# Moving one transfer of the residual within SyncE's loop order, in a decoder layer on one core

## The chip, the cores and the metric

The kernel runs on one core of a Trainium2 chip. The metric is the device time of one execution in microseconds (us), as the median of several runs. The engines are TensorE (PE; its weight loads are PEld), VectorE (DVE), ScalarE (ACT), GpSimd (POOL) and SyncE (SP), which here issues every DMA.

## The reference

One decoder layer over 16 batches of 256 tokens by 256 channels, in float32: self-attention, cross-attention over 256 context tokens by 128 channels with 16 heads, and a gated feed-forward block that mixes each token with the one before it. Cut to what matters:

```python
x = x + self_attention(layernorm(x))            # softmax over the queries, one head of 256
x = x + cross_attention(layernorm(x), ctx, ctx) # 16 heads of 16, ends in concat @ Wo + bo
h = layernorm(x); h_prev = shift_by_one_token(h)
x = x + sigmoid((mu_r*h + (1-mu_r)*h_prev) @ W_r) * (relu((mu_k*h + (1-mu_k)*h_prev) @ W_k)**2 @ W_v)
```

The transfer that the change moves carries the residual of the second sum: the x that `concat @ Wo` is added to, with `bo` already in it.

## The kernel before, in words

**Work and stages.** A batch is one unit of work, 256 tokens as two tiles of 128 partitions. It goes through the layer in stages, and some six batches are under way at once, each in another stage. The order of the work on each engine is written out by hand: a table FILL for the start, a table ORDER for the loop, a table DRAIN for the end (lines 47 to 217). An entry such as `res_late@3` in ORDER means: in the pass that starts batch k, do this step for batch k minus 3. The loop (`run`, line 401) covers batches 8 to 15 in four rounds of two passes, so ORDER is gone through eight times. Engines meet only at semaphores, and every engine takes its list strictly in order: a step that waits holds up all that stands behind it on that engine.

**SyncE's pass.** SP waits for a step's semaphores, issues its DMA and goes on; it does not wait for the transfer. In a pass, near its end, stand in this order: `rec_write1` (L551, the reciprocals of the softmax denominators to DRAM), `rec_read0` (L558, back as OR), `val_read1` (L544), `rows` (L516, the row maxima mxT of batch k-3 into QX), `q_zero` (L494), `rec_read1` (L558), `res_late` (L511), `q_stack0` and `q_stack1` (L485, three DMAs each, the queries QS of batch k-2 into QX), `store` (L564, the finished batch k-5 to the output). Then the next pass begins with `load_c` (L448) and `o_write0` (L525).

**The stacks of queries.** `q_stack` moves the high and low halves of the queries into the 128 rows of QX. TensorE's `max0` (L995, the first of the 16 products from which row maxima are taken) waits for all six DMAs, in `max_product` (line 975): `pe.wait_ge(q_stacked, 6 * 16 * (b + 1))`. In TensorE's order `weigh0` (L1022, outb<-E,VX) stands before `max0`, and `head8` (L1007) behind it.

**The residual.** GpSimd's `res_bias` (line 649, L653) writes x1b, the result of self-attention with `bo` added. `res_late` copies x1b to a second buffer, x1b_late, 256 KB from SBUF to SBUF:

```python
def move_residual(b, n):
    ready, used = counts(b + 1, tail_uses("proj", b - 2))
    sp.wait_ge(x1b_ready, ready)
    if some(used):
        sp.wait_ge(tail_taken, used)
    sp.dma_start(x1b_late[n][:, :, :], x1b[n][:, :, :]).then_inc(late_moved[n], 16)
```

Two steps wait for the copy: VectorE's `projected` (`take_proj`, line 1184, L1189), which adds x1b_late to the projected heads, and `res_bias` two batches later, which writes the same x1b buffer again. VectorE's `projected@4` of a pass takes the batch whose `res_late@3` was in SP's pass before. `store` (line 560) waits for `y_ready`, which GpSimd's `last_sum` gives (L698, ff<-x,ff).

Of the kernel before, what the change touches and what calls it, by code (L numbers as in the profile page):

```python
# [150 lines left out]
ORDER = {  # L151
    "sync": """
        load_c@1 o_write0@4 load_x@0 den_read0@4 val_read0@4 o_write1@4 k_stack1@2 rec_write0@4 den_read1@4
        k_stack0@2 rec_write1@4 rec_read0@4 val_read1@4 rows@3 q_zero@2 rec_read1@4 res_late@3 q_stack0@2
        q_stack1@2 store@5""",
    "gpsimd": """
        step@5 mix_lo0@5 mix_lo1@5 rstd2@2 act_sq@5 act_lo@5 divide0@4 last_sum@5 divide1@4 cat_lo0@4 cat_lo1@4
        res_bias@2 values@2 rstd1@0 rstd3@4 v_lo@1""",
# [1126 lines left out]
```

## Time and profile before

| what | value |
|---|---|
| median of 3 runs | 617.0 us (616.92 to 620.15) |
| the profiled execution, its own time | 612.25 us |
| span of that execution | 610.5 us |
| PE busy | 537.2 us, 88% |
| DVE / ACT / POOL busy | 421.0 us, 69% / 337.4 us, 55% / 275.4 us, 45% |
| DMA engines busy | 48.7% of 16 engines' span |
| granted TensorE clock, mean | 0.979 |

The busy shares say that TensorE has the most work, but also that it stands still for some 12% of the span. In the loop a pass takes about 33 us. Times inside the execution are counted from the start of the span. A DMA has two times: the one in which SP issues it, and the one from its issue to its landing, when its semaphore is full and a waiting engine can go on. The chain of waits follows the execution back from its last instruction: what lies on it sets the end.

### The profile page before, as it was taken

To read this page: it belongs to the slowest core of one execution; us is meant where nothing else is said; L and a number is where in the kernel's file an instruction comes from. 1 tells how busy PE (TensorE), PEld (TensorE's weight loads), DVE (VectorE), ACT (ScalarE), POOL (GpSimd) and SP (SyncE) were. 2 spreads that over 40 slices of the span, in tenths; PEclk is the share of its full clock that TensorE was granted. 3 is DMA by queue.
4 is the path that set the end of the run, shared out by engine and by line. 5 is a ranking of instruction groups with operands and counts; after the bars stand their busy time and mean duration, and the time that the engine had idled before them with its cause. 6 is when DMAs were issued, how large, how long until landed. Compare 5 with 4: busy or idle time off the path is not lost.

```text
span 610.5 us, 13557 instructions
## 1 busy us (share of the span) xinstructions
PE 537.2 (88%) x4327; PEld 445.3 (73%) x4327; DVE 421.0 (69%) x923; ACT 337.4 (55%) x684; POOL 275.4 (45%) x320
## 2 busy tenths in 40 slices
PE   6398997999899898979898989989898899798996
PEld 6385766787778677777777778777778686576785
DVE  4178685968877595969686886959594969573230
ACT  3251465757484656666574838485665657454511
POOL 5036113445444536453553535363645554425353
PEclk9699999999999899999999999999998999999999
DMA  4546636372737456463736465565656463611300
GB/s 123 103 89 105 89 80 124 90 129 69 150 59 171 68 115 124 104 136 87 123 80 134 73 128 106 110 126 97 122 107 121 109 98 85 117 43 58 96 23 18
DMA packets 74473, 60.88 MB, mean 100 GB/s; under 512 B 16032, under 2 KB 72384, under 8 KB 74432
## 3 DMA queue, kind: packets, MB, share of 16 engines
q1 hardware_dynamic: 74432, 60.36, 48.7%
q8 instruction: 23, 0.38, 0.3%
q14 instruction: 18, 0.15, 0.1%
HBM read 17.57 MB, written 12.85 MB: 50 GB/s over the span
## 4 chain that ended last, share of the span: by engine, by line
PE 44%; DMA 18%; DVE 14%; SPq 10%; issue 7%; POOL 4%; ACT 3%; POOLq 0%; DVEq 0%; ACTq 0%
PE work L890 11%; PE tailb L890 8%; PE score L1007 7%; PE max L995 6%; PE outb L1022 6%; DVE mx L1174 6%; DMA hden<-o_dram 4%; DMA QX<-QS 3%; DMA QX<-mxT 3%; DMA o_dram<-OU 3%; SPq L485 3%; PE work L898 2%; DMA cin<-in_ctx 2%; DMA OR<-r_dram 2%; DVE h L1122 2%
## 5 line engine op out<-in xcount | busy, mean ns | idle before, releaser
L1174 DVE TENSOR_REDUCE mx<-max 128x2 f32<-128x512 f32 x256 | 167.0, 682 | 14.3 <-PE max L995 12.2
L789 ACT ACTIVATE E<-score 128x512 f32<-128x512 f32 x256 | 144.7, 597 | 45.1 <-PE score L1007 42.0
L995 PE MATMUL max<-KX,QX 128*128 128x512 f32 x256 | 103.8, 441 | 12.1 <-DVE mx L1174 4.3
L1007 PE MATMUL score<-QX,KX 128*128 128x256 f32 x512 | 97.3, 294 | 18.6 <-DMA QX<-mxT 12.4
L1007 PEld LDWEIGHTS score<-QX,KX 128*128 128x128 f32 x512 | 78.0, 191 | 32.7 <-ACT E L789 13.3
L995 PEld LDWEIGHTS max<-KX,QX 128*128 128x128 f32 x256 | 45.5, 189 | 40.7 <-DVE mx L1174 23.7
L1022 PE MATMUL outb<-E,VX 128*32 128x256 f32 x1024 | 66.8, 387 | 0.0
L664 POOL TENSOR_TENSOR OD<-OD,OR 128x256 f32<-128x256 f32 x32 | 23.4, 732 | 70.9 <-DMA OR<-r_dram 46.5
L688 POOL TENSOR_TENSOR step<-act 128x512 f32<-128x512 f32 x16 | 16.6, 1041 | 63.1 <-ACT act L821 63.1
L1022 PEld LDWEIGHTS outb<-E,VX 128*32 128x32 f32 x1024 | 27.8, 110 | 23.2 <-issue 5.2
L1144 DVE TENSOR_REDUCE nmax<-work 128x2 f32<-128x512 f32 x15 | 10.4, 691 | 45.8 <-PE work L890 45.8
L638 POOL TENSOR_TENSOR V<-v_full,V 128x512 fp32r<-128x512 f32 x16 | 20.5, 1283 | 43.3 <-ACT V L775 35.0
L681 POOL TENSOR_TENSOR XR<-mixr,XR 128x512 fp32r<-128x512 f32 x16 | 20.8, 1297 | 34.4 <-ACT XR L812 20.1
L633 POOL TENSOR_TENSOR rs<-ve,half 128x2 f32<-128x2 f32 x48 | 33.3, 695 | 3.8
L1122 DVE SCALAR_TENSOR_TENSOR h<-x,mv,rs 128x256 f32<-128x256 f32 x64 | 31.3, 529 | 5.3 <-POOL rs L633 4.9
L1189 DVE TENSOR_TENSOR x<-tailb,x1b_late 128x512 f32<-128x512 f32 x16 | 11.1, 692 | 31.5 <-PE tailb L890 31.5
L673 POOL TENSOR_TENSOR step<-h3T 128x512 f32<-128x512 f32 x16 | 16.7, 1041 | 32.2 <-ACT h3T L807 32.2
L631 POOL TENSOR_TENSOR ve<-mv,eps 128x2 f32<-128x2 f32 x48 | 9.3, 194 | 46.9 <-DVE mv L1115 46.8
L890 PE MATMUL tailb<-w_wvf,KA 128*128 128x256 f32 x192 | 26.6, 288 | 2.6 <-POOL KA L693 2.6
L890 PE MATMUL tailb<-w_wo,catT 128*128 128x256 f32 x192 | 27.9, 298 | 1.1 <-POOL catT L668 1.1
L796 ACT ACTIVATE OU<-outb 128x512 f32<-128x512 f32 x32 | 19.2, 599 | 16.5 <-PE outb L1022 16.5
L681 POOL TENSOR_TENSOR XK<-act,XK 128x512 fp32r<-128x512 f32 x16 | 20.5, 1279 | 16.1 <-ACT XK L812 16.1
(159 smaller groups left out, 1177.6 us busy)
## 6 DMA issues: line engine op xcount, KB each, us to landing
KX<-KS SPq DMA_DIRECT2D x96, 128.0 KB, 4.1
QX<-QS SPq DMA_DIRECT2D x96, 128.0 KB, 4.7
o_dram<-OU SPq DMA_DIRECT2D x32, 256.0 KB, 2.2
xin<-in_x SPq DMA_DIRECT2D x16, 256.0 KB, 2.8
x1b_late<-x1b SPq DMA_DIRECT2D x16, 256.0 KB, 3.3
OD<-o_dram SPq DMA_DIRECT2D x32, 128.0 KB
OR<-r_dram SPq DMA_DIRECT2D x32, 128.0 KB
out<-ff SPq DMA_DIRECT2D x16, 256.0 KB, 4.1
```

The costliest lines, as they stand in the source:

```text
L633: pool.tensor_tensor(ln["rs"][:, :], ln["ve"][:, :], half[:, :], ALU.pow).then_inc(ln["s_rs"], 1)
L638: pool.tensor_tensor(parts[:, 1, :, :], full[:, :, :], parts[:, 0, :, :].bitcast(F32), ALU.subtract).then_inc(done, 1)
L664: pool.tensor_tensor(OD[:, t, :], OD[:, t, :], OR[:, t, :], ALU.mult).then_inc(cat_ready[t], 1)
L681: pool.tensor_tensor(parts[:, 1, :, :], full[:, :, :], parts[:, 0, :, :].bitcast(F32), ALU.subtract).then_inc(mix_lo[n], 1)
L789: act_e.activation(E[:, h % PB, :], scoreb[h % 2][:, :], ACT.Exp, scale=HEAD_SCALE).then_inc(exp_done, 1)
L796: act_e.activation(OU[:, 2 * t:2 * t + 2, :], outb[:, :].rearrange("p (g q) -> p g q", g=2), ACT.Copy)\
L890: ins = pe.matmul(dst, lhs[:, a, k, cols_l], rhs[:, b, k, cols_r], start=(k == 0 and i == 0), stop=(k == tiles - 1 and i == 2))
L995: ins = pe.matmul(max_bank(name)[:, :], QX[n][:, i, tile(t)], KX[n][:, i:H:HB, :], start=True, stop=True)
L1007: ins = pe.matmul(scoreb[h % 2][:, T * t:T * (t + 1)], KX[n][:, h, tile(t)], QX[n][:, h % HB, :], start=True, stop=True)
L1022: ins = pe.matmul(outb[VW * j:VW * (j + 1), T * (g % 2):T * (g % 2 + 1)], VX[n][:, t, h, :], E[:, h % PB, T * t:T * (t + 1)], start=(t == ...
L1122: ins = dve.scalar_tensor_tensor(out=ln["h"][:, t, :], in0=src[:, t, :], scalar=ln["mv"][:, t, 0:1], in1=ln["rs"][:, t:t + 1].to_broadcast ...
L1174: dve.tensor_reduce(mx[:, t, i:H:HB], max_bank(name)[:, :].rearrange("p (h k) -> p h k", h=2), AX.X, ALU.max).then_inc(max_taken, 1)
```

## The change

In SyncE's ORDER table `res_late@3` moves from in front of `q_stack0@2` to behind `store@5`, which makes it the last step of the pass. Nothing else changes: FILL, DRAIN, the other engines' tables and every wait are the same.

```diff
     "sync": """
         load_c@1 o_write0@4 load_x@0 den_read0@4 val_read0@4 o_write1@4 k_stack1@2 rec_write0@4 den_read1@4
-        k_stack0@2 rec_write1@4 rec_read0@4 val_read1@4 rows@3 q_zero@2 rec_read1@4 res_late@3 q_stack0@2
-        q_stack1@2 store@5""",
+        k_stack0@2 rec_write1@4 rec_read0@4 val_read1@4 rows@3 q_zero@2 rec_read1@4 q_stack0@2 q_stack1@2
+        store@5 res_late@3""",
```

In the instructions of SP, in the first of the two passes that the loop's body holds, this stood there before (L429 and the rows marked ISA are waits and address arithmetic; a DMA row gives destination, source and shape):

```order
L516 DMA QX<-mxT 2x8x256
L494 DMA QX<-KX 2x8x256
L429 ISA
L558 DMA OR<-r_dram 128x1x256
L429 ISA
L511 DMA x1b_late<-x1b 128x512
L429 ISA
L485 DMA QX<-QS 16x8x256 x3
```

And this stands there now, in the same place of SP's list, down to the start of the next pass:

```order
L558 DMA OR<-r_dram 128x1x256
L429 ISA
L485 DMA QX<-QS 16x8x256 x3
L429 ISA
L485 DMA QX<-QS 16x8x256 x3
L564 ISA
L564 DMA out<-ff 128x2x256
L429 ISA
L511 DMA x1b_late<-x1b 128x512
L429 ISA
L448 ISA
L448 DMA cin<-in_ctx 128x2x128
```

The six DMAs of the queries follow directly on the second OR; the residual stands between the store and the next pass's load of the context. The second pass of the body ends the loop; the piece of the difference there, on SP:

```order
 L564 ISA
 L564 DMA out<-ff 128x2x256
+L429 ISA
+L511 DMA x1b_late<-x1b 128x512
 L405 REGISTER_ALU
 L405 COMPARE_AND_BRANCH
```

There the residual is the last thing issued ahead of the loop's branch. No instruction is added or removed, and the other four engines' lists are the same row for row.

## Rows read from the trace of the kernel before

**Rows 1.** The chain of waits, part of one pass: start, us, what.

```profile
331.51 0.54 SPq L511
...
332.29 0.61 SPq L485
...
335.60 5.36 DMA QX<-QS
...
341.28 0.50 PE max L995
```

**Rows 2.** Timeline of SP, end of one pass: start, us, line, DMA, count.

```profile
296.06 0.57 SPq L516 DMA_DIRECT2D QX<-mxT  x1
...
297.46 0.63 SPq L558 DMA_DIRECT2D OR<-r_dram  x1
298.39 0.55 SPq L511 DMA_DIRECT2D x1b_late<-x1b  x1
299.18 4.10 SPq L485 DMA_DIRECT2D QX<-QS  x6
303.55 0.41 SPq L564 DMA_DIRECT2D out<-ff  x1
304.35 0.40 SPq L448 DMA_DIRECT2D cin<-in_ctx  x1
311.18 0.36 SPq L525 DMA_DIRECT2D o_dram<-OU  x1
```

**Rows 3.** Timeline of PE, `max0` of the eight loop passes; brackets: idle before, releaser.

```profile
240.88 0.70 PE L995 MATMUL max<-KX,QX 128*128 128x512 f32 x2 [0.59 <-issue]
...
274.88 0.49 PE L995 MATMUL max<-KX,QX 128*128 128x512 f32 x1 [1.09 <-DMA QX<-QS]
...
307.85 0.50 PE L995 MATMUL max<-KX,QX 128*128 128x512 f32 x1 [0.86 <-DMA QX<-QS]
...
341.28 0.50 PE L995 MATMUL max<-KX,QX 128*128 128x512 f32 x1 [0.58 <-DMA QX<-QS]
...
374.04 0.49 PE L995 MATMUL max<-KX,QX 128*128 128x512 f32 x1 [0.83 <-DMA QX<-QS]
...
406.77 0.50 PE L995 MATMUL max<-KX,QX 128*128 128x512 f32 x1 [0.32 <-DMA QX<-QS]
...
439.61 0.49 PE L995 MATMUL max<-KX,QX 128*128 128x512 f32 x1 [0.28 <-DMA QX<-QS]
...
473.79 0.50 PE L995 MATMUL max<-KX,QX 128*128 128x512 f32 x1
```

**Rows 4.** Timeline of all engines, same pass as rows 2: DVE and POOL steps.

```profile
294.49 0.85 DVE L1137 SCALAR_TENSOR_TENSOR QS<-work,bq_c,QS 128x256 fp32r<-128x256 f32 x2
...
298.17 1.27 POOL L698 TENSOR_TENSOR ff<-x,ff 128x512 f32<-128x512 f32 x1
...
305.02 0.69 DVE L1189 TENSOR_TENSOR x<-tailb,x1b_late 128x512 f32<-128x512 f32 x1 [0.73 <-PE tailb L890]
```

**Rows 5.** Query stacks of DRAIN (no residual just ahead): issue ns, starts, landing.

```profile
L485 SPq DMA_DIRECT2D QX<-QS x6: 551/600/616, 496.4 to 499.7; - x6
DMA to landing us min/median/max: 4.1/4.9/5.2
```

**Rows 6.** Query stacks of a FILL pass (no residual just ahead): same columns.

```profile
L485 SPq DMA_DIRECT2D QX<-QS x6: 549/608/618, 195.7 to 198.9; - x6
DMA to landing us min/median/max: 4.5/5.3/6.1
```

**Rows 7.** Line L511, all 16 copies of the residual: issue to landing.

```profile
DMA to landing us min/median/max: 2.3/3.3/4.6
```

**Rows 8.** Timeline of SP, `rows` of three other passes.

```profile
329.21 0.57 SPq L516 DMA_DIRECT2D QX<-mxT  x1
...
428.07 0.56 SPq L516 DMA_DIRECT2D QX<-mxT  x1
...
461.04 0.57 SPq L516 DMA_DIRECT2D QX<-mxT  x1
```

**Rows 9.** The page's DMA queues: packets, MB, share of 16 engines.

```profile
q1 hardware_dynamic: 74432, 60.36, 48.7%
```

## The prediction

> **What bounds the kernel now.** I read four views in this order. The page first: TensorE is busy for 88% of the span, so the question is what it waits for in a loop pass. Then the chain of waits: in a middle pass it runs down SP's list one DMA after the other, through the issue of the residual, through the six DMAs of the queries, through the landing of the last of them, to TensorE's `max0` [rows 1]. The reader is to see that the residual's 0.54 us stand *on* that chain although nobody waits for the residual there: the chain only passes through it because SP issues in order. Third, SP's own timeline: the second OR at 297.46, the residual at 298.39, the queries from 299.18, with no pause for a semaphore between them [rows 2]. The queries themselves had been ready since 294.49 + 0.85 = 295.3 [rows 4], so in this stretch SP's issuing, not the data, sets when they leave. Last, TensorE at `max0` in all eight passes: in six it stands idle until the queries land, in one (the first) it is idle and the profile names no releaser, in the last it doesn't wait [rows 3]. The waits are 0.59, 1.09, 0.86, 0.58, 0.83, 0.32 and 0.28 us, together 4.55. I count the unnamed one too: it stands at the same matmul in the same place of the pass. 4.55 us is all that earlier queries can give back at this place.
>
> **The change part by part.** *Taken from in front of the queries:* one DMA issue. From the residual's start to the first query DMA it is 299.18 - 298.39 = 0.79 us, and 332.29 - 331.51 = 0.78 in the next pass [rows 1, 2]. So the six query DMAs leave 0.79 us sooner in each of eight passes.
>
> *Do they also land 0.79 sooner?* That needs the distance from the first issue to the last landing to stay. With the residual just ahead it is 335.60 + 5.36 - 332.29 = 8.67 us in one pass; in the pass of rows 2 the landing can be read off TensorE only, which starts at 307.85, 8.67 after the first issue as well [rows 1 to 3], some 0.3 of it the start-up that rows 1 show between landing (340.96) and matmul (341.28), so 8.35. Without the residual just ahead it is 499.7 + 5.2 - 496.4 = 8.5 us in DRAIN [rows 5] and 198.9 + 6.1 - 195.7 = 9.3 in a crowded FILL pass [rows 6]. The mean with the residual is 8.5. So the distance neither shrinks by the residual's absence nor, by the nearest row (DRAIN), grows. I take it as unchanged: landing 0.79 sooner. The bounds are nothing gained (9.3, which would add 0.8 and eat the 0.79) and the whole wait gone.
>
> The Trainium skill, page "DMA: Bandwidth & Descriptors", section "Queues, rings and completion order", says that each DMA engine takes the descriptors of a queue in ring order. By that the residual's 256 KB, which spread over the same engines ahead of the queries, delay them by their transfer too, so that all of the 4.55 us would go. No distance above bears this out: rows 5 and 6 have none shorter than those with the residual.
>
> *What TensorE gains.* Per pass the smaller of its wait and 0.79: 0.59 + 0.79 + 0.79 + 0.58 + 0.79 + 0.32 + 0.28 + 0 = 4.14 us.
>
> *What of it reaches the end.* After `max0` TensorE runs on to the products, the head outputs and the chain of denominators whose end, `rec_write1`, stands ahead of `rows` in SP's list. From `max0` to the next `rows` it took 296.06 - 274.88 = 21.18 and 329.21 - 307.85 = 21.36 us where the wait was long (1.09, 0.86), and 428.07 - 406.77 = 21.30 and 461.04 - 439.61 = 21.43 where it was short (0.32, 0.28) [rows 2, 3, 8]. So an earlier `max0` is followed by an equally earlier next pass, but for about 0.10 us (21.27 against 21.37). I charge 0.10 in each of the five passes that gain over half a microsecond, 0.5 in all. **Sum: 4.14 - 0.5 = 3.6 us.**
>
> *Put behind the store:* the same 0.79 us of issue, so load_c stays at its time (304.35), and SP then idles until 311.18 [rows 2]; nothing behind it is late. The store itself leaves 0.79 sooner, at 302.8; it needs ff, done at 298.17 + 1.27 = 299.4 [rows 4], so it still finds its semaphore set and holds nobody up. The residual leaves at about 303.6 and lands after 3.3, at most 4.6 us [rows 7], by 308.2. Who needs it: the add at 305.02 [rows 4] reads the batch that SP moved one pass before; the batch moved here is read one pass, 33 us, later (329.21 - 296.06 = 33.15 from pass to pass [rows 2, 8]), near 338, and GpSimd's overwriting of the source comes a pass later too. Cover: some 30 us; cost nothing. If that cover were gone, an add that needed it at 305 would wait 3.2 us a pass. Its own waits (x1b and the earlier add) ended in the pass before. In the last pass the copy of DRAIN follows right behind, as before.
>
> *What is late next.* Once `max0` waits no more, the pass is set by `rows`, the first heads, and TensorE's run from there; the passes with 0.32 and 0.28 are almost that already.
>
> **Against which time.** The durations come from an execution of 612.25 us (span 610.5); by it the changed kernel would take 608.6. The median of the runs is 617.0, 4.75 more, of which I don't see where it lies; I apply the same 3.6 us to it: **613.4 us**, 0.58% less. A measurement of this kernel can tell about 0.5%, 3.1 us, from no change.
>
> **The rivals.**
> *B, the residual's transfer was in the way too:* the queries land 0.79 plus up to its engine time sooner. That time: 60.36 MB took 48.7% of 610.5 us [rows 9], 297 us, so 0.262 MB take 1.29 us. All seven waits go: 4.55 - 0.5 = 4.05, 612.9 us. For it: nearly all packets run in one queue [rows 9]. Against it: the distances above. Chance 0.08. The section of the Trainium skill named above is the rule that gives this time.
> *C, the landing gives part back:* the queries now follow the 128 KB of OR at once, 0.9 us behind it where it was 1.7, and their distance grows by 0.4, half way from 8.5 to the 9.3 of rows 6. Then five passes gain 0.39 and two 0.32 and 0.28: 2.55 us, 614.4 us, not to be told from no change. For it: rows 6, and DRAIN too follows OR directly. Against it: DRAIN's 8.5. Chance 0.30.
> *D, the wait only changes its place* (or the queries' landing hangs on something that the move doesn't touch): TensorE gets to the next wait sooner and stands there; 617.0 us. Against it: the constant 21.2 to 21.4 us. Chance 0.07.
> *E, slower:* behind the store the residual runs beside the tail of the queries. The last query DMA would leave at about 301.9 and land at 306.7; the residual, issued at 303.6, falls into that. If the engines serve both at once, and it costs the queries its whole 1.29 us, they land 0.50 later than now, in seven passes 3.5 us: 620.5 us. It decides from the point where the residual takes over 0.79 us from the queries. For it: the store's 256 KB already stand there, so the engines have more to do than the queries. Against it: the residual just ahead of them, closer than it will be behind them, makes the queries' distance no longer than DRAIN's [rows 1, 5]. Chance 0.05.
>
> **How the numbers follow.** The forecast has 0.50; B 0.08, C 0.30, D 0.07, E 0.05. Faster by over 0.5%: forecast and B, 0.58. Within 0.5%: C and D, 0.37. Slower: E, 0.05. The range goes down to seven passes that gain the full 0.79 (the runs of 617 us may have longer waits than the profiled one): 617.0 - 5.5 = 611.5. Up it takes in C and D with half a microsecond for the scatter: 617.5. E and the ends of the others, under 2 in 10, are left out. The forecast with B alone spans 611.5 to 613.9.
>
> **What would show it.** In the profile after: the queries' first DMA 0.9 us behind the second OR; from it to the last landing still 8.3 to 8.7 us (about 7.2 for B, 8.9 for C, over 9.3 for E); `max0`'s waits on the queries down to 0.3 in all; the residual issued 0.8 behind the store and landed within 5 us; no wait on x1b_late at DVE or POOL; passes of about 32.5 us instead of 33. I am wrong if the waits of `max0` stay, or if they go and the time from `max0` to the next `rows` grows by as much.

## The result and the profile after

The changed kernel is faster. The runs beside each other have a median of 617.22 us before and 612.51 us after (20 runs each); the ratio is 0.9891, with a 95% interval of 0.9866 to 0.9916, which on 617 us is 5.2 to 8.3 us less, 6.7 in the middle. Forecast were 3.6 us. The two medians are only 4.7 us apart; the ratio leaves out the three slowest executions of the changed kernel, over 615 us, as being in a slower state. The changed kernel was timed twice more among the experiments: 0.9934 (0.9909 to 0.9958) and 0.9931 (0.9896 to 0.9966), 4.1 and 4.2 us less. So the direction is settled, and the size lies between 4 and 7 us.

The two profiled executions alone would have misled: spans of 610.5 and 609.5 us, one microsecond apart. The loop tells more. From the DMA of the row maxima in the first loop pass to that in the eighth it took 231.90 us before and 226.86 after, 5.0 less; the part ahead of it, whose instructions are the same, happened to be 6.3 us longer (the first of these DMAs at 235.45 instead of 229.14).

SP's timeline at the end of a pass, after, to be read against [rows 2]:

```profile
397.42 0.62 SPq L544 DMA_DIRECT2D OD<-o_dram  x1
398.22 0.57 SPq L516 DMA_DIRECT2D QX<-mxT  x1
398.92 0.54 SPq L494 DMA_DIRECT2D QX<-KX  x1
399.64 0.63 SPq L558 DMA_DIRECT2D OR<-r_dram  x1
400.51 3.90 SPq L485 DMA_DIRECT2D QX<-QS  x6
404.68 0.41 SPq L564 DMA_DIRECT2D out<-ff  x1
405.37 0.53 SPq L511 DMA_DIRECT2D x1b_late<-x1b  x1
406.89 0.41 SPq L448 DMA_DIRECT2D cin<-in_ctx  x1
```

The queries start 0.87 us behind the second OR instead of 1.72, and 2.29 behind the row maxima instead of 3.12. The landing of the same six DMAs (shortest, median, longest):

```profile
L485 SPq DMA_DIRECT2D QX<-QS x6: 547/599/613, 400.5 to 403.8; - x6
...
DMA to landing us min/median/max: 3.4/4.3/5.0
```

The last of the six leaves at 403.8 and lands after 5.0, at 408.8. So 8.3 us lie between the first issue and the last landing; the mean over the eight loop passes is 8.4 in this execution and was 8.4 before. What TensorE waits for in the stretch from 225 to 480 us, before (us in total, times, longest):

```profile
PE score L1007 <- DMA QX<-mxT: 11.4, 8, 1.8
PE max L980 <- DVE mx L1174: 8.5, 8, 1.1
PE max L995 <- DMA QX<-QS: 4.0, 6, 1.1
PE max L995 <- issue: 0.6, 1, 0.6
```

And the same view of the same stretch after:

```profile
PE max L980 <- DVE mx L1174: 8.6, 8, 1.1
PE score L1007 <- DMA QX<-mxT: 7.5, 8, 1.9
PE max L995 <- issue: 0.2, 1, 0.2
PE score L1007 <- ACT E L789: 0.2, 1, 0.2
```

The waits of `max0` (L995) on the queries, 4.6 us over the loop [rows 3], are gone but for 0.2, as forecast. But `head0`, the first product that needs the row maxima, waits for them (L1007 on QX<-mxT) 3.9 us less too, and nothing in front of that transfer had been touched. That is what the forecast did not have, and what the experiments have to explain. The chain of waits of the pass shows what sets the time now, to be read against [rows 1]:

```profile
398.22 2.06 DMA QX<-mxT
400.28 0.12 issue
400.40 0.73 PE score L1007 x4
...
407.89 1.00 PE outb L1022 x16
408.89 0.24 issue
409.13 0.50 PE max L995
```

In this pass it goes through the row maxima and TensorE's own run to `max0` now, no longer through the queries.

### The profile page after: what moved, and what is told of

Its sections match the earlier page's. It is cut to its first block, busy times and chain, and to the rows that moved or that the text cites. A ratio compares the mean times of both kernels' runs of the same rounds, so it can differ in the third digit from the quotient of the medians.

```text
span 609.5 us, 13557 instructions
## 1 busy us (share of the span) xinstructions
PE 539.9 (89%) x4327; PEld 445.2 (73%) x4327; DVE 423.1 (69%) x923; ACT 337.8 (55%) x684; POOL 275.5 (45%) x320
## 4 chain that ended last, share of the span: by engine, by line
PE 55%; DMA 13%; DVE 11%; SPq 7%; issue 7%; POOL 3%; ACT 3%; POOLq 0%; DVEq 0%; ACTq 0%
PE work L890 14%; PE tailb L890 11%; PE score L1007 9%; PE outb L1022 9%; PE max L995 8%; DVE mx L1174 5%; DMA hden<-o_dram 3%; DMA QX<-mxT 3%; DMA OR<-r_dram 2%; DMA cin<-in_ctx 2%; PE work L898 2%; SPq L485 2%; PE tailb L898 2%; DVE h L1122 1%; ACT E L789 1%
## 5 line engine op out<-in xcount | busy, mean ns | idle before, releaser
L789 ACT ACTIVATE E<-score 128x512 f32<-128x512 f32 x256 | 144.7, 597 | 35.9 <-PE score L1007 33.3
L1007 PE MATMUL score<-QX,KX 128*128 128x256 f32 x512 | 98.1, 295 | 16.2 <-DMA QX<-mxT 9.1
L995 PE MATMUL max<-KX,QX 128*128 128x512 f32 x256 | 104.6, 446 | 7.7 <-DVE mx L1174 4.1
L1007 PEld LDWEIGHTS score<-QX,KX 128*128 128x128 f32 x512 | 78.2, 190 | 31.2 <-ACT E L789 14.7
L995 PEld LDWEIGHTS max<-KX,QX 128*128 128x128 f32 x256 | 45.9, 191 | 36.4 <-DVE mx L1174 23.6
L1144 DVE TENSOR_REDUCE nmax<-work 128x2 f32<-128x512 f32 x15 | 10.4, 692 | 39.9 <-PE work L890 39.9
L1189 DVE TENSOR_TENSOR x<-tailb,x1b_late 128x512 f32<-128x512 f32 x16 | 11.1, 692 | 31.9 <-PE tailb L890 31.9
```

The lines of the kernel that those rows point to most:

```text
L789: act_e.activation(E[:, h % PB, :], scoreb[h % 2][:, :], ACT.Exp, scale=HEAD_SCALE).then_inc(exp_done, 1)
L995: ins = pe.matmul(max_bank(name)[:, :], QX[n][:, i, tile(t)], KX[n][:, i:H:HB, :], start=True, stop=True)
L1007: ins = pe.matmul(scoreb[h % 2][:, T * t:T * (t + 1)], KX[n][:, h, tile(t)], QX[n][:, h % HB, :], start=True, stop=True)
```

## The experiments

Two theories stood against each other. **Slot:** only the residual's place in SP's list counts; it made the queries leave 0.79 us later. **Bytes:** its 256 KB also held up other transfers, the row maxima's first of all, which would explain `head0`'s shorter wait. In the text, "distance" is the time from the first query DMA's issue to the last landing, and "the seven passes" the stretch from the row maxima's DMA of the first loop pass to that of the eighth. A place such as +2.25 is counted in us from the issue of that pass's row maxima. An undisturbed pass is one of no more than 33.2 us. "The changed kernel" is the one with the change on record.

**e0_before: the kernel before, a second execution.** No edit.

> The kernel before, unchanged, for a second profiled execution. In the first one seven passes (from the DMA of the row maxima in the first loop pass to the one in the eighth) took 231.9 us, TensorE waited 4.0 to 4.6 us for the queries at max0 in seven passes, and 0.9 to 1.8 us a pass for the row maxima at head0; their DMA landed 3.0 us after its issue where the chain showed it. If these are properties of the order, they come again within about 0.5 us (seven passes 231 to 233 us). If they are scatter of one execution, the seven passes lie nearer to the 226.9 us of the changed kernel.

The seven passes took 234.7 us, no shorter than in the first execution. TensorE's rows at `head0` and `max0` of one pass:

```profile
404.26 0.74 PE L1007 MATMUL score<-QX,KX 128*128 128x256 f32 x4 [0.68 <-DMA QX<-mxT]
413.72 0.49 PE L995 MATMUL max<-KX,QX 128*128 128x512 f32 x1 [1.30 <-DMA QX<-QS]
```

The row maxima left at 402.01, so `head0` started at +2.25, though the residual was in its old place, and `max0` at +11.7, as in the undisturbed passes of the first execution (+11.5 to +11.9). The expected waits did not come again: `max0` waited 10.2 us over the loop, not 4 to 4.6, and `head0` 7.5 instead of 11.4. The *sum* of the two came again: 17.7 against 16.0. So what the first execution showed at `max0` was one share of a wait that the two places divide between them.

The seven passes of this execution hold one of 35.6 us, the first. Two of the stretches from one row maxima's DMA to the next; the third number from the end is the granted clock:

```profile
core 0: us, PE busy (x) PEld busy (x) DVE busy (x) ACT busy (x) POOL busy (x), PEclk, DMA share, GB/s
233.05:268.66 35.61, 31.35 (x253) 25.07 (x251) 25.23 (x58) 20.24 (x42) 16.38 (x19) 0.95 0.49 102
402.01:434.82 32.81, 29.67 (x253) 24.88 (x252) 25.63 (x57) 20.62 (x42) 16.42 (x19) 1.00 0.54 110
```

In the first the clock was at 0.51 from 245.6 to 249.1, the lower of its two levels (1.2 of 2.4 GHz), right behind a wait of 1.82 us at `max0`. So "the six passes", from the row maxima's DMA of the second loop pass to that of the eighth, are the fairer measure: in all six executions of the two kernels they ran at 1.00. Here they took 199.1 us, 198.0 in the first execution.

**e1_after: the changed kernel, a second execution and a time.** No edit.

> The changed kernel, unchanged, for a second profiled execution and a time. Theory slot (only the 0.79 us of issue in front of the queries counts): max0 waits under 0.5 us in all, head0's waits for the row maxima stay at 0.9 to 1.8 us a pass, seven passes 228 to 229 us. Theory bytes (the residual's transfer also held up the row maxima, issued 2.3 us ahead of it): the row maxima land after 2.1 to 2.7 us, head0 waits 0.4 to 1.1 us, seven passes about 227 us, 5 us less than before, and the time 1% below before.

Ratio 0.9934 (0.9909 to 0.9958); the seven passes 225.9 us, the six 193.2. `max0` waited 0.6 us over the loop, `head0` 7.4, together 8.0: half of what both waited before. `head0` stood 2.4 to 2.7 us behind the row maxima, which looks like the bytes theory, until it is held against e0, where it stood at 2.25 to 2.65 in six passes of eight with the residual in place.

**e2_tiny: the slot without the bytes.** The changed order, with a DMA of 2 KB in the residual's old place.

```diff
-... q_zero@2 rec_read1@4 q_stack0@2 q_stack1@2 store@5 res_late@3
+... q_zero@2 rec_read1@4 dummy@3 q_stack0@2 q_stack1@2 store@5 res_late@3
+sp.wait_ge(dummied, used)
+sp.dma_start(scratch[:, :, 0:2], W["wo"][:, 0, :, 0:2].bitcast(F32)).then_inc(dummied, 16)
```

One more such DMA, without a wait, stands in FILL, so that the loop's wait never is for zero.

> The changed order, with a DMA of 2 KB (from a weight to a scratch tile that nobody reads) in the residual's old place, so that the slot in SP's list is taken again but hardly any bytes. Theory slot: all comes back, queries 0.79 us later, seven passes about 231 us, time as before. Theory bytes: the queries are late again and max0 waits some 0.3 to 0.8 us a pass, but the row maxima still land after 2.1 to 2.7 us; seven passes 228.5 to 230 us, about half of the gain stays.

Ratio 1.0016 (0.9987 to 1.0045): all of the gain is lost to a DMA of 2 KB. The profiled execution was one of the longest of the twelve (620.4 us, 616.1 in the median), and its first loop pass took 36.1 us at a granted clock of 0.95; the six passes, at 1.00, took 198.3 us, the time of before. SP in one pass:

```profile
403.01 0.58 SPq L524 DMA_DIRECT2D QX<-mxT  x1
...
404.45 0.62 SPq L566 DMA_DIRECT2D OR<-r_dram  x1
405.26 0.67 SPq L519 DMA_DIRECT2D scratch<-w_wo  x1
406.17 3.93 SPq L487 DMA_DIRECT2D QX<-QS  x6
```

The queries start 1.72 us behind OR again. `head0` (at +2.5 in this pass) waited 8.8 us over the loop and `max0` 9.1, together 17.9, about as much as before. The slot theory had this, the bytes theory did not.

**e3_full: the slot with the bytes, and the moved copy besides.** As e2, but with `scratch[:, :, :]` and the full 256 KB.

> The changed order, with a copy of 256 KB (from a weight to a scratch tile that nobody reads) in the residual's old place: the same slot and the same bytes as before, and the moved copy in its new place besides. Theory slot: the same as with the 2 KB. Theory bytes: row maxima landing after 3.0 us again, seven passes 231 to 232 us, the time of before (ratio 0.997 to 1.003), and slower than with the 2 KB by some 2 us. If it is slower than before by over 1 us, the copy in its new place costs something.

Ratio 1.0028 (0.9993 to 1.0062), not to be told from the 2 KB; the six passes 200.1 us, `head0` and `max0` together 18.0. The row maxima did not land later for it: `head0` stood on average 2.74 us behind them, 2.71 with the 2 KB. The distance was longer, by the mean of the eight passes 8.8 us against 8.5 with the 2 KB, which is within the spread of the passes (8.2 to 9.5). So the bytes may be worth 0.3 us a pass to the queries, and are not shown to be; the slot is worth the rest. Whether the moved copy costs anything in its new place this run does not settle: 1.0028 would be 1.7 us, and the interval holds nothing as well as 3.8 us.

**e5_between: the residual between the two stacks.**

```diff
-... rec_read1@4 q_stack0@2 q_stack1@2 store@5 res_late@3
+... rec_read1@4 q_stack0@2 res_late@3 q_stack1@2 store@5
```

> The residual between the first three and the last three DMAs of the queries. max0 waits for all six. Theory slot: the last three leave 0.79 us later than in the changed kernel, so the last landing stands 11.5 us behind the row maxima's DMA as before, not 10.5; passes 32.9 us, all of the gain lost (ratio 0.998 to 1.003). Rival, it is the first of the queries (or the row maxima's landing) that counts: the gain stays, ratio 0.990 to 0.995.

Ratio 1.0009 (0.9981 to 1.0037): the gain is gone though the first three queries leave as early as in the changed kernel. SP in one pass:

```profile
434.86 1.89 SPq L485 DMA_DIRECT2D QX<-QS  x3
437.05 0.52 SPq L511 DMA_DIRECT2D x1b_late<-x1b  x1
437.74 1.87 SPq L485 DMA_DIRECT2D QX<-QS  x3
```

The last landing stood 11.2 to 12.3 us behind the row maxima's DMA, where the changed kernel has 10.4 to 11.4. It is the last of the six that counts. The six passes took 199.1 us. In this execution `head0` came late again (3.03 us behind the row maxima on average), and the waits divide as in the first one of before: `head0` 11.1, `max0` 5.0, together 16.1.

**e9_before and e10_after: a third execution of each.** No edit.

> The kernel before, a third profiled execution. If the first one, on which the prediction rested, was unusual in that its row maxima landed late (head0 2.65 to 3.36 us behind their DMA), then here as in the second one head0 stands at 2.3 to 2.6 in most passes, max0 waits 1.0 to 1.4 us a pass for the queries, 8 to 10 us in all, and max0 stands 11.5 to 11.9 us behind the row maxima's DMA in undisturbed passes all the same. If the second one was the unusual one, the waits are 4 to 5 us in all.

`max0` waited 8.2 us, `head0` 8.9, together 17.1, and `max0` stood at +11.5 to +11.8 in the undisturbed passes; the seven passes took 233.0 us, the six 198.9. So the first execution was the unusual one in how the waits divide, and not in their sum.

> The changed kernel, a third profiled execution and a third time. With eight passes that gain 0.79 us each: 6.3 us, ratio 0.990. With the sum of the prediction: 3.6 us, ratio 0.994. The two timed so far, 0.989 and 0.993, lie on either side; max0 10.8 to 11.2 us behind the row maxima's DMA in undisturbed passes.

Ratio 0.9931 (0.9896 to 0.9966), nearer to the sum of the prediction than to 6.3 us. `max0` waited 0.4, `head0` 9.5, together 9.9; the seven passes 228.2 us, the six 195.2. Over three executions each, the seven passes are 233.2 us before and 227.0 after on average, 0.9 us a pass, but this counts the slow pass of e0. The six passes took 198.0, 199.1 and 198.9 us before and 193.8, 193.2 and 195.2 after: 0.77 us a pass, about the slot of 0.79. `head0` stood 2.79 us behind the row maxima on average before and 2.64 after, a difference well inside the scatter of the executions (2.60 to 3.03 before). So nothing shows that the change shortened `head0`'s wait; in the first pair it was scatter.

**e11_front_store: behind the queries, in front of the store.**

```diff
-... q_stack0@2 q_stack1@2 store@5 res_late@3
+... q_stack0@2 q_stack1@2 res_late@3 store@5
```

> The residual behind the queries, but in front of the store. Theory slot: nothing but the queries' issue counts, so the time is that of the changed kernel (ratio to before 0.989 to 0.995), with the store 0.8 us later for nobody. If the residual's bytes beside the tail of the queries cost something, here they come 0.7 us closer to it: queries' distance above 8.7 us and a ratio above 0.995.

Ratio 0.9947 (0.9910 to 0.9983), that of the changed kernel beside it within the intervals. The distance was 8.3 to 8.5 us in four of the eight passes and 8.9 to 9.2 in the other four, the one figure against the slot theory here (8.1 to 8.8 in e10); `max0` waited 1.4 us over the loop, 1.0 more than in e10. The seven passes took 230.0 us, one of them, of 34.4, at a granted clock of 0.95. Which of the two orders is better at the tail can't be told from this.

**e6_rows, e7_zero, e8_both: what bounds the pass now.** Three further edits of the changed kernel: one way to `max0` made shorter (e6 that over `head0`, e7 that over the queries), and both (e8).

```diff
 # e6
-... rec_write1@4 rec_read0@4 val_read1@4 rows@3 q_zero@2 rec_read1@4 q_stack0@2 q_stack1@2
+... rec_write1@4 rec_read0@4 rows@3 val_read1@4 q_zero@2 rec_read1@4 q_stack0@2 q_stack1@2
 # e7
-... k_stack0@2 rec_write1@4 rec_read0@4 val_read1@4 rows@3 q_zero@2 rec_read1@4 q_stack0@2 q_stack1@2
+... k_stack0@2 q_zero@2 rec_write1@4 rec_read0@4 val_read1@4 rows@3 rec_read1@4 q_stack0@2 q_stack1@2
 # e8
-... k_stack0@2 rec_write1@4 rec_read0@4 val_read1@4 rows@3 q_zero@2 rec_read1@4 q_stack0@2 q_stack1@2
+... k_stack0@2 q_zero@2 rec_write1@4 rec_read0@4 rows@3 val_read1@4 rec_read1@4 q_stack0@2 q_stack1@2
```

> The changed order, with the DMA of the row maxima one place earlier, in front of the second read of values, so that head0 can start some 0.8 us sooner; the queries leave when they did. In the changed kernel max0 is reached by two ways that end within 0.3 us of each other: the queries' landing, and TensorE's run from head0. If that tie is the bound, head0 comes 0.8 us sooner, max0 waits 0.6 to 0.8 us more for the queries, and the time is that of the changed kernel (ratio to before 0.990 to 0.996). If TensorE's run alone bounds it: another 5 us less (ratio 0.982 to 0.987).

Ratio 0.9944 (0.9908 to 0.9979): the changed kernel's, as the tie had it, but not for the reason given. In the profiled execution, the longest of the twelve (620.4 us), the granted clock was 0.95 in the first three loop passes and in the eighth, which took 34.6 to 35.6 us, and 1.00 in the four between, which took 31.9 to 32.4. TensorE's waits from 320 to 470 us, which covers those four:

```profile
PE max L980 <- DVE mx L1174: 5.3, 5, 1.1
PE score L1007 <- ACT E L789: 3.0, 4, 1.0
PE max L995 <- issue: 0.3, 1, 0.3
```

`head0` no longer waits for the row maxima, and `max0` hardly for the queries; a later head waits for ScalarE's exponentials (L789) instead, up to 1.0 us a pass, where the changed kernel shows 0.2 to 0.4 us in one pass of each execution.

> The changed order, with the DMA that clears a row of QX moved in front of rec_write1, where SP waits 2 us for the reciprocals anyway, so that the queries leave 0.7 us sooner behind the row maxima; head0 stays. By the tie: the queries land 0.7 us sooner, max0 starts when TensorE comes to it, 0 to 0.2 us a pass gained over the changed kernel (ratio to before 0.989 to 0.995). If the queries' landing alone bounds it: another 0.7 us a pass, 5 us (ratio 0.982 to 0.987).

Ratio 0.9896 (0.9845 to 0.9948). The queries left 1.6 us behind the row maxima instead of 2.3, and the last landed at +9.7 to +10.7 instead of +10.4 to +11.4; `max0` waited 0.3 us over the loop, `head0` 8.3. `max0` started at +11.03 on average, where the changed kernel has +11.03 to +11.22, and the seven passes took 226.3 us against its 225.9 to 228.2. So the tie holds on this side: earlier queries alone bring no further 5 us.

> Once more the changed order with the clearing DMA in front of rec_write1, beside the changed kernel on the same chip. By the tie it gains 0 to 0.2 us a pass over the changed kernel, at most 1.5 us: not to be told from it (ratios within 0.003 of each other). If it beats both, its ratio is 0.004 or more below that of the changed kernel.

0.9898 (0.9865 to 0.9931) beside 0.9931 for the changed kernel on the same chip, and 226.6 us for the seven passes. The ratios of this order, 0.9896 and 0.9898, are lower than two of the changed kernel's three, but the intervals lie over each other: a gain of some 2 us over the changed kernel is possible and not shown.

> Both moves together: row maxima one place earlier and the clearing in front of rec_write1. Both ways to max0 are then some 0.7 to 0.8 us shorter. By the tie this gives what neither gives alone: passes 31.4 us instead of 32.1, some 5 us less than the changed kernel, ratio to before 0.982 to 0.988. If something else bounds the pass (the max products on VectorE, or the values that now come later to GpSimd), it is that of the changed kernel, 0.990 to 0.996.

Missed: ratio 0.9898 (0.9838 to 0.9958), the seven passes 229.2 us (225.9 to 228.2 in the changed kernel), so no gain over the changed kernel shows. Both ways were not shortened. The queries' landing in one pass of e8, and TensorE's waits from 225 to 480 us:

```profile
L485 SPq DMA_DIRECT2D QX<-QS x6: 547/608/623, 396.5 to 399.9; - x6
DMA to landing us min/median/max: 4.3/5.2/6.1
```

```profile
PE max L980 <- DVE mx L1174: 8.5, 8, 1.1
PE score L1007 <- ACT E L789: 7.7, 8, 1.3
PE max L995 <- DMA QX<-QS: 1.5, 3, 0.8
PE max L995 <- issue: 0.9, 3, 0.4
```

The distance grew to 9.4 us here (from 396.53 to 405.96), and to 9.3 to 10.0 in six of eight passes, where the changed kernel's mean is 8.4. Now the second read of values and the second OR, 128 KB each, both leave within 1.6 us ahead of the queries. The Trainium skill's page "DMA: Bandwidth & Descriptors", section "Queues, rings and completion order", says that a DMA engine consumes descriptors in ring order, so one looks for a delay from what stands just ahead. e8 fits that, with some 1.0 us; e3 hardly does: there an OR of 128 KB and a copy of 256 KB left within 1.6 us ahead of the queries, and the mean distance was 8.8. So the bytes just ahead can't be the whole cause in e8, and what it is about these two reads (they come from DRAM, e3's copy stays in SBUF) is open. The second brake is the exponential, in three rows of the same pass:

```profile
399.95 0.74 POOL L664 TENSOR_TENSOR OD<-OD,OR 128x256 f32<-128x256 f32 x1 [1.73 <-issue]
...
400.72 0.42 ACT L803 ACTIVATE catT<-OD 128x256 fp32r<-128x256 f32 x1 [1.34 <-POOL OD L664]
...
401.67 0.50 PE L1007 MATMUL score<-QX,KX 128*128 128x256 f32 x2 [1.02 <-ACT E L789]
```

GpSimd's division waits, by the code, for the second OR and the values (the profile names no releaser for this row); ScalarE's `cat_hi1` waits for GpSimd, ahead of the next exponential in its list; TensorE's next head waits for that exponential. So behind the tie there is a third way of nearly the same length.

## Why the prediction was right and where it was wrong

**The bound** was named rightly: SP's list, one slot of which the residual held on the chain, and `max0` waiting at its end. **The slot** of 0.79 us was right: the queries start 0.8 us nearer to the row maxima. **The unchanged distance** was right: 8.1 to 9.1 us after, 8.1 to 8.8 before, in the two first executions, with the same mean of 8.4. **The cover behind the store** was right: the residual was issued 0.7 us behind the store (405.37 against 404.68) and landed 4.5 us later, nearer to the upper end given, and in one pass of the loop 5.9, beyond it; no wait of VectorE or GpSimd on it shows.

**The step that failed is the term "per pass the smaller of its wait and 0.79", 4.14 us.** The mechanism was the right one and the size was off. I read the waits at `max0`, 0.28 to 1.09 us, as a property of the order, and so as a cap. They are what is left when `head0` has had its share: `head0` starts 2.2 to 3.4 us after the issue of the row maxima that it waits for, from pass to pass and from execution to execution, and where it starts late, TensorE waits less for the queries when it gets to `max0`. Only the last landing of the queries keeps its place, some 11.6 us behind the row maxima, and the sum of both waits is steadier than either: 16.0, 17.7 and 17.1 us in three executions of the kernel before, 7.8, 8.0 and 9.9 in three of the changed one. The first execution of before had the late `head0` (3.03 us on average, 2.60 and 2.75 in the others) and hence the short waits at `max0`: 4.6 us over the loop, 10.2 and 8.2 in the others.

The eighth pass, which I counted as nothing to gain because `max0` did not wait, was no property of the order either: there the granted clock was 0.51 from 465.0 to 468.5, behind a wait of 1.74 us at `head0`, so TensorE came late to `max0`; in the other two executions `max0` waits 0.69 and 0.89 us in that pass. With the full 0.79 in all eight passes the term would have been 6.3 us, and the six passes bear that out with 0.77 each. The timings of the whole gave 6.7, 4.1 and 4.2, so two of the three lie as near to the forecast as to this. The sum of the two waits is a guide and no measure: it fell by 8.4 us over the eight passes, more than the time did, and where the rest went no run shows.

**The charge of 0.5 us** for what does not reach the end was wrong as well. From `max0` to the next row maxima the second to eighth passes take 21.15 us on average after and 21.27 before [rows 2, 3, 8 have four of these]; in e0, whose waits at `max0` were long, they take 21.17. So a longer or a shorter wait leaves the stretch behind it alone; two and two intervals, 0.1 apart and with a spread as wide, were no ground for the charge.

**The rivals.** B, the transfer in the way: not shown; 2 KB in the slot cost as much as 256 KB, within the intervals. One reading held against it was loose: the 8.5 us of rows 5 is shorter than one of the two distances with the residual, 8.67. C, the landing gives part back: not in this change, but a longer distance is part of what stopped e8. D and E did not come. **What is late next** was named half: `rows` and TensorE's run from `head0` do set the pass now, but a third way, from the second OR over GpSimd and ScalarE to the heads, is nearly as long (e6, e8).

**Still open:** whether the whole gains 4 or nearly 7 us. The intervals of the three timings overlap, so 0.9891 and 0.993 need not differ at all. The loop's eight passes at 0.77 give 6.2 us and the spans of the three profiled executions each differ by 5.4 on average, where two timings have 4.1 and 4.2; the part ahead of the loop's first row maxima varies by up to 6.3 us between executions, which covers this, but no run separates it.

## What to carry to other kernels

A DMA that nobody needs soon should not stand in front of one that an engine waits for: on a queue that issues in order it costs its slot, here 0.7 to 0.9 us a pass for 256 KB as for 2 KB. Where two waits of one engine hang on the same list, add them before you cap a gain by one of them, as late data at the first shortens the second; and take such a wait from more than one execution, after a look at the clock of the passes compared. When two or three ways to the same instruction end within a few tenths, expect little from shortening one.

## What the runs showed of the hardware that was not expected

The DMA of the row maxima, the same 16 KB each time, let `head0` start anything from 2.2 to 3.4 us after its issue, with no cause that the edits found. One of the six query DMAs of a pass sometimes took up to three times as long to issue. Within the loop all that took over 1 us fall into its second and third pass, in twelve of the fourteen profiles and in both orders. In the profile after:

```profile
L485 SPq DMA_DIRECT2D QX<-QS x6: 547/603/1712, 303.9 to 308.3; - x6
```

The median is 0.60 us and one is 1.71; that pass's distance is 8.6 us, where the mean of the loop is 8.4. Behind some waits TensorE's clock fell: after 1.74 us (first execution of before), 1.82 (e0), 1.90 (e11) and 2.18 (e2) the granted clock was 0.51 for 3.5 us, and those passes took 34.0 to 36.1 us, the others of the same loops 32.2 to 34.1. Behind waits of 1.87 us in the profile after and 2.23 in e5 it stayed at 1.00. And identical instructions ahead of the loop's first row maxima reached them between 229.1 and 235.5 us in six executions, as much as this whole change is worth.
